# Channel sums of the second LayerNorm on VectorE, 32-row products for the head's inverse roots, and a new spread of the key chunks

## The diff under test

VectorE adds the four channel tiles of `x2` into one tile `sum2`, and later the four tiles of squares into the same tile; one product with `mean_w` then replaces four, for the mean and for the variance. The product that spreads the head's inverse roots reads only the 32 rows of `con` and `hr` that belong to its tile. The chunk counts are spread anew: there is one more place, between the product with `Wo` and the mean.

```diff
-K_FILL = [2, 6, 8, 12, 16, 24]
+K_FILL = [2, 5, 7, 10, 13, 16, 24]
...
+    sum2 = at("sum2", pH, [P, OWN])
...
+        def add_tiles(of, m, made, before):
+
+            dve.wait_ge(made, before + m + 1)
+            if m >= 2:
+                dve.wait_ge(x2_summed, (ET - 1 if of is hsq else 0) + m - 1)
+            dve.tensor_tensor(sum2[:], of[:, 0, :] if m == 1 else sum2[:], of[:, m, :], ALU.add).then_inc(x2_summed, 1)
+
         dve.wait_ge(x_own_loaded, 32)
         for m in range(ET):
             dve.wait_ge(wo_filled, m + 1)
             dve.tensor_tensor(x2[:, m, :], x2[:, m, :], bank[:, m, 0:OWN], ALU.add).then_inc(x2_ready, 1)
+            if m >= 1:
+                add_tiles(x2, m, x2_ready, 0)
         dve.tensor_scalar(maskf[:], mask8[:], 1.0, -MASKED, ALU.subtract, ALU.mult).then_inc(mask_made, 1)
         dve.wait_ge(mean_filled, 1)
         dve.wait_ge(x2_ready, ET)
         for m in range(ET):
             dve.tensor_tensor(xc2[:, m, :], x2[:, m, :], bank[:, MEAN2, 0:OWN], ALU.subtract).then_inc(centred, 1)
+        for m in range(1, ET):
+            add_tiles(hsq, m, squared, ET)
         key_parts(1, 0)
...
         key_fill(K_FILL[2])
         pe.wait_ge(rstd_ready, HEAD_LN)
         for m in range(ET):
-            rows(bank[:, m, 0:OWN], [(con[:, C_HBC + m * P:C_HBC + (m + 1) * P], hr[:])]).then_inc(hrstd_filled, 1)
+            q = slice(QUAD * m, QUAD * (m + 1))
+            rows(bank[:, m, 0:OWN], [(con[q, C_HBC + m * P:C_HBC + (m + 1) * P], hr[q, :])]).then_inc(hrstd_filled, 1)
         key_fill(K_FILL[3])
         pe.wait_ge(*weight_loaded("Wo"))
         pe.wait_ge(scaled, ET)
         by_input(lambda m: bank[:, m, 0:OWN], W["Wo"], lambda t: att[:, t, :], gated, wo_filled)
-        for t in range(ET):
-            pe.wait_ge(x2_ready, t + 1)
-            ins = pe.matmul(bank[:, MEAN2, 0:OWN], mean_w[:], x2[:, t, :], start=(t == 0), stop=(t == ET - 1))
-        ins.then_inc(mean_filled, 1)
         key_fill(K_FILL[4])
-        for t in range(ET):
-            pe.wait_ge(squared, ET + t + 1)
-            ins = pe.matmul(bank[:, VAR2, 0:OWN], mean_w[:], hsq[:, t, :], start=(t == 0), stop=(t == ET - 1))
-        ins.then_inc(var_filled, 1)
+        pe.wait_ge(x2_summed, ET - 1)
+        rows(bank[:, MEAN2, 0:OWN], [(mean_w[:], sum2[:])]).then_inc(mean_filled, 1)
         key_fill(K_FILL[5])
+        pe.wait_ge(x2_summed, 2 * (ET - 1))
+        rows(bank[:, VAR2, 0:OWN], [(mean_w[:], sum2[:])]).then_inc(var_filled, 1)
+        key_fill(K_FILL[6])
```

More of the change, by code:

```diff
@@ L384, in layer @@
     haffine, gated, wo_filled, x2_ready = sem("haffine"), sem("gated"), sem("wo_filled"), sem("x2_ready")
+    x2_summed = sem("x2_summed")
     xk_ready, xr_ready = sem("xk_ready"), sem("xr_ready")
```

## The program it belongs to

```python
m = jnp.mean(a4, axis=-1, keepdims=True)                # per head, 16 channels
var = jnp.mean((a4 - m) ** 2, axis=-1, keepdims=True)
att = ((a4 - m) * jax.lax.rsqrt(var + EPS)).reshape(b, l, E) * gn_w + gn_b
x = x + att * g @ Wo.T
xn2 = _ln(x, ln2_w, ln2_b)                              # over E = 512 channels
sx2 = _token_shift(xn2, state[:, i0])
xk = xn2 + sx2 * ffn_maa_k
xr = xn2 + sx2 * ffn_maa_r
rr = jax.nn.sigmoid(xr @ ffn_Wr.T)
kk = jnp.square(jax.nn.relu(xk @ ffn_Wk.T))
x = x + rr * (kk @ ffn_Wv.T)
...
K = (a @ Wk.T).reshape(B, Ta, HEADS, HEAD_DIM).transpose(0, 2, 1, 3)   # a = LayerNorm(ctx_2048)
```

## Baseline

| | before |
|---|---|
| median of 3 runs | 271.48 us (271.24 to 292.5) |
| the profiled execution's own time | 274.49 us |
| span of the profile, slowest core | 272.7 us (all cores: 271.5 to 272.7) |
| granted TensorE clock, mean | 0.983 to 0.989 on all cores |
| TensorE matmul (PE) busy | 251.8 us, 92% |
| VectorE (DVE) busy | 193.0 us, 71% |
| ScalarE (ACT) busy | 115.3 us, 42% |
| GpSimd (POOL) busy | 139.7 us, 51% |
| share of the chain that ended last | PE 81%, DVE 7%, DMA 5% |

### Its profile

How to read it: one execution, slowest core, us unless ns; L and a number is a source line. 1 busy time by engine, 2 the same in 40 slices (tenths; PEclk the granted TensorE clock), 3 DMA queues, 4 the chain that set the end, 5 groups by cost and what they waited for, 6 DMA issues and landing times.

```text
span 272.7 us, 4136 instructions; the slowest of 8 cores (271.5 to 272.7 us)
## 1 busy us (share of the span) xinstructions
PE 251.8 (92%) x1522; PEld 174.9 (64%) x1522; DVE 193.0 (71%) x342; ACT 115.3 (42%) x211; POOL 139.7 (51%) x100
## 2 busy tenths in 40 slices
PE   0699989999999999999999999997888999999993
PEld 0545758876543676676678888885755565666762
DVE  2599896999599899898561477048889767677062
ACT  2378304784450812413350263106506455556440
POOL 1000540098398899999664000220017979687940
PEclk9999999988699999999999999999999999999999
DMA  6999984699996486301860784784034700000002
GB/s 127 272 311 330 298 286 150 151 264 289 236 250 168 102 240 130 100 2 35 270 160 0 178 207 109 174 192 152 1 77 106 170 2 0 3 0 3 0 2 78
DMA packets 17380, 38.35 MB, mean 141 GB/s; under 512 B 2782, under 2 KB 4735, under 8 KB 16976
## 3 DMA queue, kind: packets, MB, share of 16 engines
q1 hardware_dynamic: 16768, 36.51, 51.3%
q10 hardware_dynamic: 592, 1.59, 1.7%
HBM read 29.87 MB, written 1.06 MB: 113 GB/s over the span
## 4 chain that ended last, share of the span: by engine, by line
PE 81%; DVE 7%; DMA 5%; SPq 3%; issue 1%; ACT 1%; ACTq 0%
PE bank L1242 16%; PE bank L1606 7%; PE bank L1361 6%; PE bank L1649 5%; PE bank L1362 5%; PE bank L1363 5%; PE bank L1629 5%; PE bank L1253 5%; DMA ctok<-in_ctok 4%; PE bank L1374 4%; PE bank L1430 3%; PE bank L1449 3%; PE bank L1674 3%; SPq L459 3%; PE bank L1438 3%; PE bank L1291 2%
## 5 line engine op out<-in xcount | busy, mean ns | idle before, releaser
L1187 DVE TENSOR_REDUCE mx<-bank 128x1 f32<-128x512 f32 x64 | 41.8, 686 | 10.6 <-PE bank L1606 9.3
L1046 DVE TENSOR_TENSOR_SCAN st<-bank,kv 128x256 f32<-128x256 f32 x64 | 40.4, 674 | 4.1 <-POOL rs L647 4.1
L925 ACT ACTIVATE pt<-bank 128x1024 f32<-128x1024 f32 x32 | 31.4, 1025 | 24.6 <-PE bank L1629 23.8
L647 POOL TENSOR_TENSOR rs<-st,r_sb 128x514 f32<-128x514 f32 x32 | 37.9, 1192 | 6.8 <-PE bank L1374 5.1
L678 POOL TENSOR_TENSOR acc<-acc,pt 128x1024 f32<-128x1024 f32 x15 | 35.9, 2396 | 3.2 <-ACT pt L925 2.3
L1606 PE MATMUL bank<-k_rows,q_rows 97*128 97x512 f32 x64 | 26.5, 447 | 5.5 <-DVE mx L1187 2.9
L1036 DVE TENSOR_TENSOR kv<-vb,bank 128x512 f32<-128x512 f32 x32 | 21.8, 683 | 4.1 <-DMA vb<-v_rows 2.0
L1606 PEld LDWEIGHTS bank<-k_rows,q_rows 97*128 97x128 f32 x64 | 11.4, 187 | 16.5 <-issue 9.7
L1629 PE MATMUL bank<-q_rows,k_rows 98*128 98x256 f32 x128 | 18.8, 288 | 0.7 <-ACT pt L925 0.4
L1629 PEld LDWEIGHTS bank<-q_rows,k_rows 98*128 98x128 f32 x128 | 17.3, 189 | 2.6 <-ACT pt L925 1.0
L661 POOL MEMSET q_rows<- 2x4096 f32 x1 | 3.5, 3507 | 29.3 <-PE bank L1242 29.3
(11 more groups left out here) (209 smaller groups left out, 552.6 us busy)
## 6 DMA issues: line engine op xcount, KB each, us to landing
vb<-v_rows SPq DMA_DIRECT2D x16, 512.0 KB, 7.9
k_rows<-k_part SPq DMA_DIRECT2D x48, 128.0 KB
ctok<-in_ctok SPq DMA_DIRECT2D x2, 1024.0 KB, 10.8
w_Wv<-in_Wv SPq DMA_DIRECT2D x2, 1024.0 KB, 14.4
w_Wk<-in_Wk SPq DMA_DIRECT2D x2, 1024.0 KB, 15.7
c<-in_cT SPq DMA_DIRECT2D x2, 1024.0 KB, 17.1
w_Wo<-in_Wo SPq DMA_DIRECT2D x2, 1024.0 KB, 6.6
w_Wr<-in_Wr SPq DMA_DIRECT2D x1, 1024.0 KB, 19.2
```

Source lines behind the costliest of these rows:

```text
L647: pool.tensor_tensor(rs[:, u % NRS], st[:, u % 2], r_sb[:, u // NPAIR, :].unsqueeze(1).to_broadcast([P, PAIR, OWN]), ALU.mult).then_inc(rs ...
L925: act.activation(pt[step % NPT][:].rearrange("p (e j) q -> p e (j q)", e=2), bank[:, e:e + 2, :], ACT.Exp, scale=SCALE).then_inc(exp_done, 1)
L1046: ins = dve.tensor_tensor_scan(st[:, u % 2, i, 1:OWN], bank[:, WPS + m // 2, m % 2 * KV:(m % 2 + 1) * KV], kv[:, u % 2, i, :], 0.0, ALU.mu ...
L1187: dve.reduce_max(mx[:, g % 2, i % HALF, n:n + 1], bank[:, tile % 2, :], AX.X).then_inc(scores_read, 1)
```

## Forecast, written ahead of the run

The prediction took TensorE to bound the stretch from the head's normalisation to 184 us: 3.8 us spared less 1.8 us of waits gives 2.0 us less, so 269.5 us, range 268.3 to 271.2.

## Measured

Run time went down by 0.75%.

The changed kernel takes 269.57 us (median of 9 runs, 268.92 to 270.87); the kernel before takes 271.81 us (median of 9). The ratio is 0.9925, with a 95% interval of 0.9903 to 0.9948: some 2.0 us less, and clear of noise. Ratios here leave out runs in which one die was held at a lower clock, such as the 292.5 us of before.

What follows compares the result with a forecast made beforehand.

Steps and rivals of the forecast that it cites:

- 3.8 us of TensorE time spared: On TensorE: mean and variance 2.6 us less together, the spreading product about 1.2 us less.
- 1.8 us of new waits: TensorE waits given back: about 0.6 us from the head's chunk, 0.4 us ahead of Wo, 0.75 us ahead of the variance.
- The sums spare 2.6 us.: Mean and variance: two of eight instructions left, 0.43 us each for 1.74 us, sparing 1.31 us twice.
- The 32-row products overlap and spare 1.2 us.: Head's spreading product: 1.89 us with 128 rows, 0.72 us with 32, as products on different row groups overlap.
- One chunk fewer ahead of the head's variance becomes 0.6 us of waiting.: Head's squares end at 135.95 us, about when the chunks ahead end, so the 0.69 us chunk removed becomes mostly waiting.
- 0.4 us of waiting ahead of Wo: Ahead of Wo: one chunk fewer and a spread 1.2 us shorter expose scaling and gating of four tiles by 0.4 us.
- 0.75 us ahead of the variance, none ahead of the mean.: VectorE's centring and three additions, 2.8 us, against three chunks, 2.1 us; three chunks ahead of the mean cover its additions.
- The eight chunks behind the variance cover its chain: Between the variance and fWk: eight chunks hide the variance's chain as before, so no new wait.
- The gain is passed on to the end as it is.: From the changed stretch to the kernel's end: the 2.0 us less carries through, as TensorE leads until 184 us.

## Review

### Why the forecast time was right though its sum was not

The forecast was 269.5 us, 2.0 us less, from 3.8 us of TensorE time spared less 1.8 us of new waits. 269.57 us was measured. The main cause is the one it named, work taken off TensorE where TensorE is the bound: putting the four-product sums back alone took the kernel to 271.99 us, and putting the 128-row spreading product back alone to 270.39 us. But between the head means and the product with fWk only 1.35 us was gained, in place of 2.0 us: 0.90 us by the 32-row products and some 0.45 us by the sums together with the new chunk counts. The rest, 0.85 us, came at the very end of the kernel, by a cause the forecast hadn't thought of. That the time came out at 269.5 us was luck: a gain 0.65 us too small and an unforeseen one of 0.85 us.

- *The sums spare 2.6 us.* Mis-sized: 2.33 us. The mean costs the path 0.45 us for 1.74, but the variance 0.70 us for 1.74, as it starts behind a wait; with the old chunk counts the mean stood behind a wait as well and took 0.70 us too.
- *The 32-row products overlap and spare 1.2 us.* The mechanism held, the size was off: eight products take 0.72 us for 1.89 us, but from their start to the next chunk it is 0.64 us for 1.54 us, and with the 128-row form back the stretch was 0.90 us longer. The Trainium skill, page "TensorE: Matmul & The Clock Gate", Part 3 "Packing small matmuls", says that products on distinct row groups run concurrently; the trace agrees.
- *One chunk fewer ahead of the head's variance becomes 0.6 us of waiting.* Mis-sized: counted from the head means, the product starts 0.68 us earlier and runs for 0.95 us instead of 0.64 us as its squares come in, and what follows it starts 0.37 us earlier for a 0.69 us chunk less: 0.32 us lost.
- *0.4 us of waiting ahead of Wo, as the scaling and gating of four tiles lie open behind a shorter spreading product and one chunk fewer.* The size held (0.45 us), the reason only in part: with the 128-row product back the wait was still 0.45 us, and with the old chunk counts it was gone. It is the missing chunk. What the gating waits for is a part of the keys, which VectorE takes ahead of it and which comes from the eighth chunk. The new counts moved that chunk from ahead of the spreading product to behind it, and Wo starts 1.8 us behind the chunk with either form of the product. Wo behind a wait also takes 7.18 us on the path for 6.94 us, a term left out.
- *0.75 us ahead of the variance, none ahead of the mean.* Right in kind, 0.86 us and none; the forecast's terms add up to less than it wrote, as 1.4 us and three times 0.43 us are 2.7 us and not 2.8 us. Dependent additions come every 0.53 us, not every 0.43 us. The eight chunks behind the variance cover its chain, as forecast: no wait stands ahead of fWk.
- In all: 2.33 + 0.90 less 0.32, 0.45, 0.24 and 0.86 is 1.36 us, and 1.35 us was measured. Moving the chunks belongs to the sums: with the old counts the changed kernel waits 1.70 us for the sum ahead of the mean and takes 269.90 us, while the new counts alone, without the rest, make the kernel slower (272.70 us). The new counts cost 1.01 us of these terms (0.32, 0.45 and 0.24), which with the 0.86 us ahead of the variance leaves 0.46 us of what the sums spare. No run has the 32-row products alone with the old counts; by an estimate from these terms they would have kept 0.90 of the 1.35 us.
- *The gain is passed on to the end as it is.* This is the step that failed. All later products kept their distance, but the last stretch became 0.85 us shorter. Six more instructions on VectorE moved the last packet of queue q14, which loads instructions, from about 1.9 us to about 20.5 us ahead of the end, out from among the output's stores. The kernel before with nothing but six one-column additions, read by nobody, has that packet 26 us ahead of the end and the same 0.85 us less in the trace (its time, 271.34 us for 272.01 us, leans that way, with an interval that reaches 1); the three kernels without added instructions on VectorE have 111.1 to 111.2 us from the product with fWk to the end, the four with them 110.3 to 110.4 us. The Trainium skill, page "Runtime: NRT & Kernel Launch", section "Instruction fetch mechanics", says that each sequencer fetches its next block of instructions by a DMA queue of its own while it runs the current one, and that crossing a block's border is mostly hidden. The runs fit a fetch of its own: the packet moves with the number of VectorE's instructions. Among the last stores its cost wasn't hidden, 0.85 us.

The cost lies in the second of the two stores: beside the q14 packet it lands in 2.8 to 3.2 us, without it in 2.0 to 2.4 us, and three or four of the 288 packets of the stores come late, on every core of the three kernels with the packet there and on none of the four without. That fits a DMA engine which the instruction packet shares with a few packets of the store; the traces read here don't name the engine of a packet, so this is not shown. That q14 is VectorE's is inferred from what moves it.

### What to carry to other kernels

Where TensorE is the bound, sum the partial tiles on an idle engine, but give the new chain of dependent additions (here 0.53 us each) filler work of the same length: the filler counts and the sums are one change. Here the counts without the sums cost 1.03 us and with them gained 0.24 us, and sums and counts together were worth about 0.45 us of the stretch, half of what the 32-row products gave. Size a shorter product by the distance from its start to the next start on its engine, not by its recorded length. Before a gain of under 1 us is credited to a change, compare distances between landmarks on every core, clock dips and the stretch behind the last issue included; a few instructions more or fewer can move an instruction load into or out of it.

### What the runs showed of the hardware that was not expected

- With a load of instructions among the last stores the end came 4.0 to 4.4 us behind their first issue, on all cores of three kernels; without it, 3.2 to 3.6 us in four kernels. Three or four late packets of 288 make the difference.
- With TensorE busy for the whole stretch and the same work, the mean granted clock from 60 to 80 us was 0.81 to 0.93 on the cores of one profiled execution and 1.00 in the other six; at 0.81 it got through 79 products for 93.
- A two-instruction product behind a wait took 0.70 us on the path, and 0.45 us when it followed other products without one.
